# Cross-attention with a soft tree behind it: separate PSUM banks for Q and projection, and stacking of queries and keys through DRAM

### What does this kernel compute?

```python
# x (2, 2048, 512), ctx (2, 77, 512), 16 heads of 32
xn = layernorm(x)
Q = heads(xn @ W_Q + b_Q);  K = heads(ctx @ W_K + b_K);  V = heads(ctx @ W_V + b_V)
attn = softmax(Q @ K.T / sqrt(32))              # 77 keys
x = x + (merge(attn @ V)) @ W_O + b_O
gate = sigmoid((layernorm(x) @ Wq.T) @ routers.T)   # 255 nodes of a binary tree
x = x + (leaf_prob(gate) @ leaf_values) @ Wout_w.T + Wout_b   # 256 leaves
```

### What was edited?

Bank 6 becomes Q's alone and bank 7 the projection's alone. The transposes of x go into bank 0 (scores), those of the context into bank 5 (PV; bank 6 for the last tile). `xT` is used in two halves. In body i, `x_T(i+3)` moves from group 3 to group 1, ahead of the first Q matmuls; the context transposes move ahead of the last Q matmuls in group 2; their copies on ScalarE move along; on VectorE `q_low` moves from group 3 to group 0 of the next body, the residual from group 0 to group 2. The stacking writes both halves to DRAM in one DMA, waits for it, and reads them back in three DMAs, instead of twelve DMAs within SBUF; the same for the keys.

```diff
+        k_rows = nc.dram_tensor("k_rows", (P, 2, KC * B * S), F16).ap()
+        q_rows = nc.dram_tensor("q_rows", (2, P, 2, KC * P), F16).ap()
...
-        tr_bank = bank[:, 6, :].bitcast(F16)
-        qw_bank = bank[:, 7, :]
+        xT_bank = bank[:, 0, :].bitcast(F16)
+        q_bank = bank[:, 6, :]
+        out_bank = bank[:, 7, :]
...
+            def by_head(rows, a):
+                return rows[:, a].rearrange("(r p) n -> p r n", p=DK)
...
                 wait(sp, ql_done, t + 1)
+                sp.dma_start(q_rows[par], qh[:]).then_inc(q_out, 16)
+                wait(sp, q_out, 16 * t + 16)
                 for at, a in enumerate((0, 1, 0)):
-                    for r in range(HG):
-                        sp.dma_start(qs[rows_of(at), par, r], qh[rows_of(r), a]).then_inc(qs_in[par], 16)
+                    sp.dma_start(qs[rows_of(at), par].rearrange("p r g t -> p r (g t)"),
+                                 by_head(q_rows[par], a)).then_inc(qs_in[par], 16)
...
             def q_chunks(i, par, ms):
                 if ms[0] == 0:
                     wait(pe, xT_ready, i + 1)
-                    wait(pe, x2_done, i - 3)
-                    if isinstance(i, int) and i <= 3:
-                        wait(pe, ql_done, i)
+                    wait(pe, ql_done, i)
...
             def project(i, ks):
                 if ks[0] == 0:
                     wait(pe, cxT_ready, i + 1)
-                    wait(pe, ql_done, min(i + 4, NT) if isinstance(i, int) else i + 4)
+                    wait(pe, x2_done, i)
...
+                    if g == 1 and has(i, 3):
+                        x_T(i + 3, 1 - par)
                     if g == 1 and has(i, 2):
...
                     if g == 2:
-                        if has(i, 2):
-                            q_chunks(i + 2, [2, 3])
                         if has(i, -1):
                             ctx_T(i - 1, 0)
                             ctx_T(i - 1, 1)
+                        if has(i, 2):
+                            q_chunks(i + 2, par, [2, 3])
                     if g == 3:
-                        if has(i, 3):
-                            x_T(i + 3, 1 - par)
...
# VectorE
-                    if g == 3 and has(i, 0, 2):
-                        q_low(i + 2)
...
-                    if g == 0 and has(i, -2) and not (isinstance(i, int) and i > NT):
-                        residual(i - 2)
+                    if g == 0 and has(i, 1):
+                        q_low(i + 1)
                     if g == 1 and has(i, -1):
                         context(i - 1, 1)
+                    if g == (0 if isinstance(i, int) and i >= NT - 1 else 2) and has(i, -2) and not (isinstance(i, int) and i > NT):
+                        residual(i - 2)
```

More of the change, by code:

```diff
@@ L167, in build @@
         bqr_in, bq_high, bq_split, gf_done = sem("bqr_in"), sem("bq_high"), sem("bq_split"), sem("gf_done")
-        ks_in = sem("ks_in")
+        k_out, q_out, ks_in = sem("k_out"), sem("q_out"), sem("ks_in")
         qs_in = [sem("qs_in0"), sem("qs_in1")]
@@ L214, in o_bank @@
             return bank[:, 4 + half, 0:H // 2 * VW]
-        STACK = 3 * HG
+        STACK = 3
         def stacked(t, par):
@@ L225, in max_room, with ctx_bank @@
                     bank[:, 0, GS:GS + 160], bank[:, 7, 0:256])[n]
-        tr_bank = bank[:, 6, :].bitcast(F16)
-        qw_bank = bank[:, 7, :]
+        xT_bank = bank[:, 0, :].bitcast(F16)
+        q_bank = bank[:, 6, :]
+        out_bank = bank[:, 7, :]
+        def ctx_bank(i):
+            return bank[:, 6 if isinstance(i, int) and i == NT - 1 else 5, :].bitcast(F16)
         def iterations_a(eng, body, body_b):
@@ L298, in rows_of @@
                 return slice(r * DK, (r + 1) * DK)
+            def by_head(rows, a):
+                return rows[:, a].rearrange("(r p) n -> p r n", p=DK)
             def stack_queries(t, par):
                 wait(sp, ql_done, t + 1)
+                sp.dma_start(q_rows[par], qh[:]).then_inc(q_out, 16)
+                wait(sp, q_out, 16 * t + 16)
                 for at, a in enumerate((0, 1, 0)):
-                    for r in range(HG):
-                        sp.dma_start(qs[rows_of(at), par, r], qh[rows_of(r), a]).then_inc(qs_in[par], 16)
+                    sp.dma_start(qs[rows_of(at), par].rearrange("p r g t -> p r (g t)"),
+                                 by_head(q_rows[par], a)).then_inc(qs_in[par], 16)
             sp.wait_ge(hi_set[K_], 1)
             sp.wait_ge(lo_set[K_], 1)
+            sp.dma_start(k_rows, khl[:].rearrange("p a c s -> p a (c s)")).then_inc(k_out, 16)
+            sp.wait_ge(k_out, 16)
             for at, a in enumerate((0, 0, 1)):
-                for r in range(HG):
-                    sp.dma_start(ks[rows_of(at), r].rearrange("p g b s -> p (g b s)"),
-                                 khl[rows_of(r), a].rearrange("p c s -> p (c s)")).then_inc(ks_in, 16)
+                sp.dma_start(ks[rows_of(at)].rearrange("p r g b s -> p r (g b s)"),
+                             by_head(k_rows, a)
+                             ).then_inc(ks_in, 16)
             for t in range(2):
@@ L412, in scores @@
                 wait(pe, sub_done, n - 1)
+                if isinstance(i, int) and (i, g) == (0, 0):
+                    pe.wait_ge(xT_ready, 3)
+                if g == 2:
+                    wait(pe, xT_ready, min(i + 4, NT) if isinstance(i, int) else i + 4)
                 if isinstance(i, int) and (i, g) == (TPB, 0):
@@ L439, in pv @@
                     wait(pe, cx_done, 2 * i + g // 2 - 1)
+                if g == 2:
+                    wait(pe, cxT_ready, i)
                 for c in range(RC):
@@ L451, in x_T @@
                 wait(pe, xnl_done, i + 1)
-                wait(pe, cxT_ready, i - 3)
+                if isinstance(i, int) and i == 0:
+                    pe.wait_ge(kf_done, 1)
+                wait(pe, xT_ready, i)
+                wait(pe, sub_done, 4 * (i - 3) + 1)
                 for a in range(2):
@@ L455, in x_T, with q_chunks @@
                         at = (a * KC + k) * P
-                        mm = nc.tensor.transpose(tr_bank[:, at:at + P], xnh[:, 0, a, k * P:(k + 1) * P], ident16[:])
+                        mm = nc.tensor.transpose(xT_bank[:, at:at + P], xnh[:, 0, a, k * P:(k + 1) * P], ident16[:])
                 mm.then_inc(xT_mm, 1)
-            def q_chunks(i, ms):
+            def q_chunks(i, par, ms):
                 if ms[0] == 0:
                     wait(pe, xT_ready, i + 1)
-                    wait(pe, x2_done, i - 3)
-                    if isinstance(i, int) and i <= 3:
-                        wait(pe, ql_done, i)
+                    wait(pe, ql_done, i)
                 for m in ms:
-                    nc.tensor.matmul(qw_bank[:, m * P:(m + 1) * P], bq_s[:, m * P:(m + 1) * P], ones16, start=True, stop=False)
+                    nc.tensor.matmul(q_bank[:, m * P:(m + 1) * P], bq_s[:, m * P:(m + 1) * P], ones16, start=True, stop=False)
                     for n, (a, w) in enumerate(PASSES):
@@ L469, in q_chunks @@
                             at = (a * KC + k) * P
-                            mm = nc.tensor.matmul(qw_bank[:, m * P:(m + 1) * P], wq_s[:, w, k, m * P:(m + 1) * P],
-                                                  xT[:, 0, at:at + P], start=False, stop=(n == 2 and k == KC - 1))
+                            mm = nc.tensor.matmul(q_bank[:, m * P:(m + 1) * P], wq_s[:, w, k, m * P:(m + 1) * P],
+                                                  xT[:, par, at:at + P], start=False, stop=(n == 2 and k == KC - 1))
                 if ms[-1] == KC - 1:
@@ L477, in ctx_T @@
                 if half == 0:
-                    wait(pe, xT_ready, min(i + 4, NT) if isinstance(i, int) else i + 4)
+                    wait(pe, cx_done, 2 * i + 2)
                 for a in range(2):
@@ L482, in ctx_T @@
                         at = (a * KC + k) * P
-                        mm = nc.tensor.transpose(tr_bank[:, at:at + P], cxh[:, a, k * P:(k + 1) * P], ident16[:])
+                        mm = nc.tensor.transpose(ctx_bank(i)[:, at:at + P], cxh[:, a, k * P:(k + 1) * P], ident16[:])
                 if half == 1:
@@ L494, in project @@
                         at = (a * KC + k) * P
-                        mm = nc.tensor.matmul(qw_bank, cxT[:, at:at + P], wo_s[:, w, k, :],
+                        mm = nc.tensor.matmul(out_bank, cxT[:, at:at + P], wo_s[:, w, k, :],
                                               start=(k == a == w == 0), stop=(k == KC - 1 and w == 1))
@@ L516, in body @@
                     leaf_values(1, [0, 1])
+                    pe.wait_ge(lv_copied, 1)
                     ctx_T(i - 1, 0)
@@ L552, in body @@
                             pe.wait_ge(bq_split, 1)
-                        q_chunks(i + 2, [0, 1])
+                        q_chunks(i + 2, par, [0, 1])
                     if g == 2:
-                        if has(i, 2):
-                            q_chunks(i + 2, [2, 3])
                         if has(i, -1):
```

(32 more changed lines are left out.)

### Where does the old version spend its time?

One profiled execution on the slowest core, in us unless ns is written; L12 is line 12 of the kernel. 1 busy time (PEld: TensorE's weight loads), 2 busy tenths in 40 slices (PEclk: granted clock), 3 DMA queues, 4 the chain that ended last, 5 costly groups with the idle time before them and its releaser, 6 DMA issues.

```text
span 546.5 us, 15810 instructions
## 1 busy us (share of the span) xinstructions
PE 471.8 (86%) x5490; PEld 369.5 (68%) x5490; DVE 415.0 (76%) x978; ACT 314.7 (58%) x589; POOL 173.6 (32%) x278
## 2 busy tenths in 40 slices
PE   5669688899999999988899999987977788988894
PEld 5347677778878878876787787775554566666661
DVE  0856487788888888887788888877644799998974
ACT  1423576666666676676567667655524666666640
POOL 2351363353344344334343543511210211111100
PEclk9898899999999999999999999999889899999999
DMA  8932656411111111111111111111000011111112
GB/s 266 372 83 39 192 185 210 131 41 41 31 41 42 33 41 41 35 36 39 37 38 34 41 41 33 41 36 38 2 0 1 1 78 75 43 77 78 77 78 115
DMA packets 35264, 39.10 MB, mean 72 GB/s; under 512 B 12621, under 2 KB 29005, under 8 KB 34332
## 3 DMA queue, kind: packets, MB, share of 16 engines
q1 hardware_dynamic: 34936, 38.61, 22.5%
q10 hardware_dynamic: 292, 0.01, 0.0%
HBM read 16.83 MB, written 8.39 MB: 46 GB/s over the span
## 4 chain that ended last, share of the span: by engine, by line
PE 41%; SPq 19%; DVE 16%; issue 9%; DMA 7%; ACT 5%; POOL 1%; DVEq 1%; ACTq 0%; POOLq 0%
SPq L305 19%; PE bank L495 9%; PE bank L470 8%; DMA wk_f<-qh 6%; PE bank L643 5%; PE bank L613 4%; PE bank L431 3%; DVE wv_f L991 3%; DVE xs L846 2%; PE bank L443 2%; DVE qh L841 2%; DVE st L950 2%; DVE wk_f L965 2%; PE bank L403 2%; PE bank L456 2%
## 5 line engine op out<-in xcount | busy, mean ns | idle before, releaser
L1067 ACT ACTIVATE pr<-df,dq 128x308 f32<-128x308 f32 x128 | 70.7, 552 | 63.0 <-DVE df L814 63.0
L470 PE MATMUL bank<-xT,wq_s 128*128 128x128 f16 x1536 | 101.6, 221 | 0.0
L806 DVE TENSOR_REDUCE mx<-bank 128x4 f32<-128x308 f32 x128 | 60.3, 471 | 53.9 <-PE bank L418 53.6
L495 PE MATMUL bank<-wo_s,v_room 128*128 128x512 f16 x384 | 94.8, 383 | 3.5 <-DVE fq_f L925 1.5
L470 PEld LDWEIGHTS bank<-xT,wq_s 128*128 128x128 f16 x1536 | 93.1, 99 | 0.1
L1073 ACT ACTIVATE pT<-bank 103x384 f16<-103x384 f32 x128 | 62.8, 490 | 29.1 <-PE bank L431 28.3
L431 PE MATMUL bank<-ident,pr 128*103 128x128 f32 x384 | 71.2, 295 | 5.4 <-ACT pr L1067 5.4
L820 DVE TENSOR_TENSOR pT<-bank,pT 103x384 f16<-103x384 f32 x128 | 69.5, 543 | 8.0 <-ACT pT L1073 8.0
L1220 POOL TENSOR_TENSOR xnh<-xn,xnh 128x512 f16<-128x512 f32 x32 | 37.6, 1174 | 117.8 <-ACT xnh L1056 117.8
L1229 POOL TENSOR_TENSOR cxh<-cx,cxh 128x256 f16<-128x256 f32 x64 | 43.2, 674 | 90.0 <-ACT cxh L1079 90.0
L814 DVE TENSOR_TENSOR df<-bank,mx 128x308 f32<-128x308 f32 x128 | 60.8, 475 | 3.4
(11 more groups left out here) (111 smaller groups left out, 788.8 us busy)
## 6 DMA issues: line engine op xcount, KB each, us to landing
wk_f<-qh SPq DMA_DIRECT2D x384, 32.0 KB, 1.8
out_x<-wk_f SPq DMA_DIRECT2D x15, 512.0 KB, 2.7
xs<-in_x SPq DMA_DIRECT2D x7, 1024.0 KB, 7.4
wk_f<-in_W_K SPq DMA_DIRECT2D x4, 256.0 KB, 4.5
wq_f<-in_W_Q SPq DMA_DIRECT2D x1, 1024.0 KB, 8.6
xs<-in_x SPq DMA_DIRECT2D x2, 512.0 KB, 10.0
wv_f<-in_W_V SPq DMA_DIRECT2D x1, 1024.0 KB, 11.4
wo_f<-in_W_O SPq DMA_DIRECT2D x1, 1024.0 KB, 13.3
```

Source lines behind the costliest of these rows:

```text
L470: mm = nc.tensor.matmul(qw_bank[:, m * P:(m + 1) * P], wq_s[:, w, k, m * P:(m + 1) * P], xT[:, 0, at:at + P], start=False, stop=(n == 2 an ...
L495: mm = nc.tensor.matmul(qw_bank, cxT[:, at:at + P], wo_s[:, w, k, :], start=(k == a == w == 0), stop=(k == KC - 1 and w == 1))
L806: nc.vector.tensor_reduce(mx[:, g % 2, :], s_of(g), AX_X, ALU.max).then_inc(max_done, 1)
L1067: nc.scalar.activation(pr[:, g % 2, 0:GS], df[:, g % 2, :], ACT.Exp, scale=dq[:, DQ_EXP:DQ_EXP + 1]).then_inc(exp_done, 1)
```

### How long did it take before?

| | |
|---|---|
| median of three runs | 545.15 us (545.15 to 549.83) |
| profiled execution: its time / its span | 548.26 us / 546.5 us |
| busy PE, DVE, ACT, POOL | 86%, 76%, 58%, 32% of the span |
| chain that ended last, by engine | PE 41%, SPq 19%, DVE 16%, issue 9%, DMA 7%, ACT 5% |
| PE busy and granted clock, 100 to 200 us | 94.5 us, 1.00 |
| PE busy and granted clock, 56 to 100 us | 37.4 of 44 us, 0.92 |
| first and last score matmul | 45.2 and 394.6 us |

### What did the forecast say?

The stacking loop was to bound the kernel: 4.5 + 6.6 = 11.1 us per tile, 0.8 more than before, 21 us over some 26 tiles; with -2 us at the start, 564 us, range 546 to 582.

### Did it help?

New time over old: 0.969, so faster.

The kernel became faster: 529.98 us (median of five runs) against 549.07 us for the kernel before, ratio 0.969 (0.963 to 0.975). In a second series of runs it was 526.86 against 546.47 us, ratio 0.966 (0.961 to 0.972). One run of the kernel before in each series was far slower than the rest (785.95 and 1631.14 us) and is left out of the ratios; without it the first median is 547.11 us.

A forecast was written before the change was run, and what follows sets the result against it.

The forecast's parts named there:

- the loop through stacking: Attention tiles: low half of Q, DMAs, landing, next high half; predicted to set the end, 11.1 us per tile after the change.
- the front of the loop: From high half of Q through exp, probability transpose, copies and context to the late low half's end: 4.5 us, formerly 1.6.
- the old stacking: Twelve DMA issues of about 0.6 us within SBUF plus the landing, counted as 8.8 us per tile.
- The stacking in two trips: Q's low and high halves written to DRAM, then read back by three DMAs: estimated 6.6 us instead of 8.8.
- The way to the other side: Stacking's write and reads land 1.2 us sooner than counted: period 9.9 us, about 534 us; chance of faster 0.13.
- the uneven stretches: Outside the even tiles only the start was counted: issue time saved for keys, x loads delaying both trips, -2 us.
- the late low half: Low half of Q on VectorE, moved to the residual's old slot; claimed to lengthen its part from 1.6 to 4.5 us.
- The bank loop: Loop on TensorE through the bank shared by Q and projection, 10.3 us per tile; separate banks were to remove it.
- TensorE's floor: Period TensorE alone would allow after losing about 0.6 us of waits per tile: about 9.8 us.

### Why was the prediction wrong?

**The main cause of the gain.** It is the stacking of Q and K with four DMAs for twelve. Put alone into the kernel before, it took the kernel from 546.47 to 532.68 us; the whole change beside it took 526.86 us. Banks and order alone, with twelve DMAs and the low half of Q in its old place, took 546.1 against 545.91 us: nothing. They gain only on top of the shorter stacking, which by itself leaves the even tiles (8 to 17 counted from 0, where each takes as long as the next) at 10.32 us.

**That the loop through stacking would set the end: right as a mechanism.** High half of Q, probability transpose and its copies, context, low half, DMA, next high half do form a closed loop once the low half of Q is moved behind the context on VectorE. With the twelve DMAs kept and all else changed, a tile took 13.10 us, where the front of the loop (4.3) and the old stacking (8.8) give 13.1, and the kernel 634.84 us.

**The stacking in two trips, priced at 6.6 us: the step that failed.** It takes 5.57 us. The prediction counted 0.6 us for the issue and 2.3 us more for the write; the landing of an equal store, 2.5 us, already contained its issue, and the write took 2.04 us from the start of its issue. So 0.9 of the 1.0 us lies in this trip. For the reads it counted 1.8 us for three issues and 1.8 to 2.2 us for the last landing; together these took 3.50 us. Here too the last issue was counted twice, since that landing also runs from the start of its issue, but the landing itself took longer than counted: the last of the three reads landed 2.56 us after its issue began. The issue price was carried over from the small DMAs within SBUF (0.63 us each in the old stacking); the write was issued in 0.34 us and a read in 0.42. With 5.57 us in place of 6.6 the prediction's own sum is 10.1 us, below the 10.3 us of before: this term alone turned the sign of what it forecast per tile.

The Trainium skill, DMA: Bandwidth & Descriptors, section Anatomy of one DMA — SWDGE (gpsimd) path, fits a DMA of that path as about 2.0 us plus its bytes at 436 GB/s, with most of the fixed part in waiting for the write to be confirmed. By it, 256 KB would take 2.6 us, an estimate for another path of issue; the trace's write, issued by SyncE, took 2.0 us. That most of a landing is a fixed part agrees with the trace: from the start of the issue, 32 KB within SBUF took 1.84 us and 256 KB to DRAM 2.04 us.

**The front of the loop, 4.5 us: nearly right**, 4.31 us. With both terms measured a turn is 9.88 us, not 11.1, and over tiles 8 to 17 the mean is 9.71 us against 10.32 before. The forecast was 0.8 us more per tile; 0.6 us less came. The way to the other side that the prediction named, both trips together 1.2 us shorter, period 9.9 and 534 us, is nearly what happened; its time is 4 us above the measured one, and it did not count what the uneven stretches gain.

**That the late low half only does harm: wrong.** The move was booked as a cost, in length of the loop. But the low half had stood ahead of the subtraction of the row maximum, and had delayed exp and with it TensorE. With everything changed except this move a tile took 10.11 us, TensorE waiting 6.3 us for exp in 200 us; with the move it took 9.71 us, with 2.0 us of such waits.

**The bank loop of 10.3 us and TensorE's floor of about 9.8 us: right, the floor to a tenth.** With the stacking alone a tile stays at 10.32 us, and the chain runs through projection, residual and Q's matmuls without a DMA. With the whole change TensorE is busy 98.84 of 100 us, against 94.51. What sets the last tenth of the 9.71 us, TensorE's work or the stacking, for which ScalarE still waits 0.9 us per tile (8.2 us in nine tiles), was not separated.

**The uneven stretches, counted as -2 us: the other failure.** The prediction took the even stretch for nearly the whole. The stacking alone, which changes nothing in that stretch, brings the last score matmul from 394.6 to 379.0 us: twelve issues in SyncE's queue had held the start (6.7 us by tile 8), the four tiles from 17 to 21, where the last landing took 3.0 and 3.4 us instead of 1.8 in two turns (45.46 to 41.83 us), and tiles 29 to 31 (22.40 to 20.40). Why those two landings took longer stays open. Of this the whole change gives back much at the start. In the new order TensorE waits 4.3 us for the second tile of x before the first Q, so the first low halves come later (34.3 us instead of 28.8 for the first), and V's moves wait behind them in SyncE's queue: the first PV matmul came at 58.2 us instead of 56.3, TensorE waiting 6.3 us for V. The even tiles repay it: 87.36 against 92.84 us for tiles 8 to 17, 77.76 against 82.58 for 21 to 29.

### What carries over to other kernels?

In a stretch where two loops have the same length, taking one away shows almost nothing there (10.32 us per tile before, 10.32 without the stacking loop, 10.16 without the bank loop); look in the chain for each, and change both or neither. A third may stand close behind them: without both a tile took 10.11 us, and only with the low half of Q moved out of exp's way 9.71. Price a DMA in a loop from its issue to its landing as one number, by a transfer of its own kind and size, and ask whether that number already holds the issue. Before booking a moved operation as a cost, look at what it stood in front of: on an engine that works in order, the place it leaves can be worth more than the place it takes.

### What did the runs show of the hardware?

A DMA's issue on SyncE did not go by its bytes: 0.63 us for 32 KB within SBUF, 0.42 for 128 KB from DRAM, 0.34 for 256 KB to DRAM (7.51/12, 1.25/3 and one, by the timeline of SyncE). So a detour through DRAM with twice the trips and more bytes (47.30 MB instead of 38.61 over the kernel's main queue) was shorter than staying in SBUF with twelve issues.

The detour took longer where loads were in flight. In SyncE's waits after, the write was waited for 1.8 us a time on average, and the write of the keys 9.5 us, behind the loads of the start. With the stacking put alone into the kernel before, the four writes issued between 55 and 89 us, behind loads of x and of weights, took 4.6 to 7.5 us from the start of the issue to the first read, against 2.0 us in the even stretch. The longest wait for a write of Q after, 3.7 us, is that of the write issued at 338.7 us, with no such load near it; its cause stays open:

```profile
SPq L317 <- DMA q_rows<-qh: 57.8, 32, 3.7
SPq L325 <- DMA k_rows<-khl: 9.5, 1, 9.5
```
